# Experts in seven tiles of 128 tokens instead of eight of 112, with the rows closed, normed and routed inside the second attention

### Which function is being tuned?

```python
x = x + tanh(g_xattn[0]) * L0_xattn(layernorm(x), ctx)
x = x + tanh(g_ffn[0]) * L0_ffn(layernorm(x))
x = x + tanh(g_xattn[1]) * L1_xattn(layernorm(x), ctx)   # ends with ctx_rows @ Wo + bo
x = x + tanh(g_ffn[1]) * L1_ffn(layernorm(x))

# L1_ffn, on flat [896, 256]
logits = flat @ router_w.T                      # 32 experts
scores = sqrt(softplus(logits))
_, idx = top_k(scores + expert_bias, 4)
topv = take_along_axis(scores, idx, axis=1)
topv = topv / (topv.sum(axis=-1, keepdims=True) + 1e-20)
out = sum over experts e of p[:, e] * clamped_swiglu(flat, wg[e], wu[e], wd[e])
out = out + clamped_swiglu(flat, shared_gate_w, shared_up_w, shared_down_w)
```

### Which lines change?

The experts work on MTILE = 7 tiles of MT = 128 tokens. The attention's output rows are closed in the same seven tiles, into the layout of the experts. In the attention's last iterations the rows of tiles 0 to 5 are also normed (`row_roots`, `norm_row` on VectorE), turned (`turn_rows` on TensorE, `keep_rows` on ScalarE) and multiplied with the router (`route`); tile 6 follows after its closing, and the logits are copied (`keep_logits`) before the barrier. The router's weights and bias are loaded in the attention. `ExpertRows.context` holds `rawT` and `k_full` of the attention first and the normed rows, their turned copy and the logits later; ten of the experts' gather buffers lie in weights of the attention that are no longer used. In `mix_experts` the norm, the turning and the router product are gone; the chain starts from the logits in SBUF, the shared expert's weights are the first load and the plan the second, and the store of the normed rows waits for nothing. All shapes [112, 8, ...] become [128, 7, ...]; the blocks stay at 59 of 128 slots.

```diff
                      self.filling.rearrange("e p w -> (e p w)")[0:n].rearrange("(p w) -> p w", p=128)).then_inc(self.filled, 16)
     def load_rows(self, sp):
-        sp.dma_start(self.rows[0:TT, :].rearrange("p (n d) -> p n d", n=NTILE), self.x2_d.rearrange("(n p) d -> p n d", p=TT)
-                     ).then_inc(self.rows_loaded, 16)
-def attend_heads(nc, ctxT_in, hw, hc, rn, dkv_d, x2_d, rows, xs, gate, ident, qT):
+        sp.dma_start(self.rows[:, 0:MTILE * D].rearrange("p (n d) -> p n d", n=MTILE),
+                     self.x2_d.rearrange("(n p) d -> p n d", p=MT)).then_inc(self.rows_loaded, 16)
...
+class ExpertRows:
+    def __init__(self, sc, rows, router_wT, expert_bias):
+        self.context = sc.sb("context", [128, 3 * SK])
+        self.xs = rows[:, 0:MTILE * D].rearrange("p (n d) -> p n d", n=MTILE)
+        self.xn_rows, self.xnT_rows = self.context[:, 0:MTILE * D], self.context[:, MTILE * D:MTILE * D + CH * NT]
+        self.xn = self.xn_rows.rearrange("p (n d) -> p n d", n=MTILE)
+        self.xnT = self.xnT_rows.rearrange("p (c t) -> p c t", c=CH)
+        first = MTILE * D + CH * NT
+        self.logits = self.context[:, first:first + MTILE * E].rearrange("p (n e) -> p n e", e=E)
+        self.router, self.bias = sc.sb("router", [128, CH, E]), sc.sb("bias", [MT, E])
...
-    CLOSING = {(NG - 1, 5): 0, (NG - 1, 10): 1, (NG, 1): 2, (NG, 5): 3, (NG, 9): 4, (NG + 1, 1): 5, (NG + 1, 5): 6, (NG + 2, 5): 7}
+    CLOSING = {(NG - 1, 5): 0, (NG - 1, 10): 1, (NG, 1): 2, (NG, 5): 3, (NG, 9): 4, (NG + 1, 1): 5, (NG + 2, 5): 6}
+    EARLY = MTILE - 1
...
-                pe.wait_ge(o_done, 4 * (n + 1))
+                pe.wait_ge(o_done, 2 * (((n + 1) * MT - 1) // S + 1))
                 if n == 0:
                     pe.wait_ge(k_kept, NKT * B)
                 wait(pe, closed_added, n)
                 for c in range(CH):
-                    mm = pe.matmul(kv_ps[0:TT, 0:D], qT[:, c, n * TT:(n + 1) * TT], hc.wo[:, c, :],
+                    mm = pe.matmul(kv_ps[:, 0:D], qT[:, c, n * MT:(n + 1) * MT], hc.wo[:, c, :],
                                    start=(c == 0), stop=(c == CH - 1))
                 mm.then_inc(closed, 1)
+            def turn_rows(tiles, bank):
+                if tiles[0] == 0:
+                    pe.wait_ge(score_kept, 4 * NCH * NG)
+                    pe.wait_ge(dca_kept, NG)
+                pe.wait_ge(row_normed, tiles[-1] + 1)
+                for c in range(CH):
+                    for k, n in enumerate(tiles):
+                        mm = pe.transpose(s_ps[:, bank + c, k * MT:(k + 1) * MT], er.xn[:, n, c * 128:(c + 1) * 128], ident[:, :])
+                    mm.then_inc(row_turned, 1)
+            def route(tiles, kept_rows):
+                pe.wait_ge(row_kept, kept_rows)
+                if tiles[0] == 0:
+                    pe.wait_ge(er.loaded, 32)
+                    kept(NG - 1, NKT - 2)
+                    kept(NG - 1, NKT - 1)
+                bank = t_ps[tiles[0] // EARLY]
+                for n in tiles:
+                    for c in range(CH):
+                        mm = pe.matmul(bank[:, n * E:(n + 1) * E], er.xnT[:, c, n * MT:(n + 1) * MT], er.router[:, c, :],
+                                       start=(c == 0), stop=(c == CH - 1))
+                mm.then_inc(logits_made, 1)
             def make_queries(t):
@@ -1593,6 +1651,15 @@
                         weigh(t - 2, WEIGH_SLOTS.index(j))
                     if (t, j) in CLOSING:
                         close(CLOSING[t, j])
+                    if (t, j) == (NG + 1, NKT - 1):
+                        turn_rows(range(4), 0)
+                    if (t, j) == (NG + 2, 3):
+                        turn_rows(range(4, EARLY), 2)
+                    if (t, j) == (NG + 2, 4):
+                        route(range(4), CH)
+            route(range(4, EARLY), 2 * CH)
+            turn_rows((EARLY,), 0)
+            route((EARLY,), 3 * CH)
         @block.scalar
         def _(act):
@@ -1640,6 +1707,12 @@
                 act.wait_ge(inv_spread, u + 1)
                 wait(act, o_taken, u)
                 act.copy(inv_all[:, :], o_ps[:, 128:128 + TT]).then_inc(inv_kept, 1)
...
+            def keep_rows(fill, tiles, bank):
+                for c in range(CH):
+                    act.wait_ge(row_turned, CH * fill + c + 1)
+                    act.copy(er.xnT[:, c, tiles[0] * MT:(tiles[-1] + 1) * MT], s_ps[:, bank + c, 0:len(tiles) * MT]
+                             ).then_inc(row_kept, 1)
                         keep_values(b, pos)
+                    if (t, j) == (NG + 1, NKT - 1):
+                        keep_rows(0, range(4), 0)
+                    if (t, j) == (NG + 2, 3):
+                        keep_rows(1, range(4, EARLY), 2)
+            keep_rows(2, (EARLY,), 0)
...
                 dve.wait_ge(closed, n + 1)
-                dve.scalar_tensor_tensor(xs[:, n, :], kv_ps[0:TT, 0:D], gate[:, 2:3], xs[:, n, :], ALU.mult, ALU.add
+                dve.scalar_tensor_tensor(er.xs[:, n, :], kv_ps[:, 0:D], gate[:, 2:3], er.xs[:, n, :], ALU.mult, ALU.add
                                          ).then_inc(closed_added, 1)
-                rn.count(dve, xs, n, closed_added, counted, averaged)
+                dve.wait_ge(closed_added, n + 1)
+                dve.bn_stats(er.stats[:, n, :], er.xs[:, n, :]).then_inc(counted, 1)
+                dve.wait_ge(counted, n + 1)
+                dve.bn_aggr(er.mv[:, n, :], er.stats[:, n, :]).then_inc(averaged, 1)
+            def row_roots(lo, hi):
+                own = slice(lo, hi)
+                dve.wait_ge(averaged, hi)
+                roots.link(dve.tensor_scalar(er.rs[:, own], er.mv[:, own, 1], RSQRT, EPS_LN * RSQRT, ALU.mult, ALU.add))
+                rsqrt(roots, er.mv[:, own, 1], er.rs[:, own], er.t1[:, own], er.t2[:, own])
+            def norm_row(n):
+                if n == 0:
+                    dve.wait_ge(kv_made, NKT * B)
+                    dve.wait_ge(scored, NCH * NG)
+                dve.tensor_scalar(er.xn[:, n, :], er.xs[:, n, :], er.mv[:, n, 0:1], er.mv[:, n, 1:2], ALU.subtract, ALU.mult
+                                  ).then_inc(row_normed, 1)
+            def keep_logits(k, tiles):
+                own = slice(tiles[0], tiles[-1] + 1)
+                dve.wait_ge(logits_made, k)
+                bank = t_ps[tiles[0] // EARLY]
+                dve.tensor_copy(er.logits[:, own, :], bank[:, tiles[0] * E:(tiles[-1] + 1) * E].rearrange("p (n e) -> p n e", e=E)
+                                ).then_inc(logits_kept, 1)
             def keep_queries(t):
...
@@ -1843,15 +1945,25 @@
                         keep_keys(projected, pos)
                     if (t, j - 1) in CLOSING:
                         add_closed(CLOSING[t, j - 1])
+                    if (t, j) == (NG + 1, 3):
+                        row_roots(0, EARLY)
+                    if t == NG + 1 and 0 <= j - 5 < EARLY:
+                        norm_row(j - 5)
+                    if (t, j) == (NG + 2, 6):
+                        row_roots(EARLY, MTILE)
+                        norm_row(EARLY)
+            keep_logits(2, range(EARLY))
+            keep_logits(3, (EARLY,))
+MT, MTILE = 128, NT // 128
 SLOT = 128
...
         self.shared_loaded, self.loaded = sc.sem("sh_ld"), sc.sem("ld")
     def load_small(self, sp):
-        router_wT, expert_bias, plan_in = self.small_in
-        sp.dma_start(self.router[:, :, :], router_wT.rearrange("(c p) e -> p c e", p=128)).then_inc(self.small_loaded, 16)
-        sp.dma_start(self.bias[:, :], expert_bias.partition_broadcast(TT)).then_inc(self.small_loaded, 16)
-        sp.dma_start(self.plan[:, :], plan_in).then_inc(self.small_loaded, 16)
         sp.dma_start(self.shared[:, :], self.weights_in[0]).then_inc(self.shared_loaded, 16)
+        sp.dma_start(self.plan[:, :], self.plan_in).then_inc(self.small_loaded, 16)
...
-        TILES = [(NBLK + t) % NS for t in range(NTILE)]
+        TILES = [t for t in ((NBLK + k) % NS for k in range(NS)) if t < MTILE]
...
         def _(pe):
-            pe.wait_ge(ew.small_loaded, 48)
-            turn_tokens(pe, None, xn, xnT, t_ps, ident, xn_ready, turned, turn_kept, turn_kept)
-            pe.wait_ge(turn_kept, 2 * CH)
-            for t in range(NTILE):
-                for c in range(CH):
-                    mm = pe.matmul(logits_ps[0:TT, t * E:(t + 1) * E], xnT[:, c, t * TT:(t + 1) * TT], wr[:, c, :],
-                                   start=(c == 0), stop=(c == CH - 1))
-            mm.then_inc(logits_made, 1)
...
         @block.scalar
         def _(act):
-            turn_tokens(None, act, xn, xnT, t_ps, ident, xn_ready, turned, turn_kept, turn_kept)
-            act.wait_ge(xn_ready, NTILE)
-            act.dma_start(xn_d.rearrange("(n p) d -> p n d", p=TT), xn[:, :, :]).then_inc(x_stored, 16)
+            act.dma_start(xn_d.rearrange("(n p) d -> p n d", p=MT), xn[:, :, :]).then_inc(x_stored, 16)
...
         def _(dve):
             ch = Chain(dve, dve_steps)
```

(115 more changed lines are left out.)

116 lines of the change are left out of this document (56 added, 60 removed).

### What did one profiled run look like?

How to read it: one execution, slowest core, us unless ns; L and a number is a source line. 1 busy time by engine, 2 the same in 40 slices (tenths; PEclk the granted TensorE clock), 3 DMA queues, 4 the chain that set the end, 5 groups by cost and what they waited for, 6 DMA issues and landing times. The chain is left out here.

```text
span 1684.0 us, 35236 instructions
## 1 busy us (share of the span) xinstructions
PE 1538.6 (91%) x12015; PEld 1268.4 (75%) x12015; DVE 1285.1 (76%) x3666; ACT 930.6 (55%) x1728; POOL 883.7 (52%) x771
## 2 busy tenths in 40 slices
PE   7899999999999999889966999999999999976895
PEld 6788888888888888788943677777777777655784
DVE  3388888888888888656656888888888888757555
ACT  3455555555555555443224777777777777732452
POOL 2266555555555554000057777677777765302776
PEclk9999999999999999999988999999999999987898
DMA  6632222333333221181020010000001005017565
GB/s 192 196 85 75 75 74 74 81 92 87 80 80 86 74 74 26 33 298 32 1 82 19 22 39 21 21 21 21 22 22 38 21 21 189 21 48 293 147 184 150
DMA packets 93298, 135.39 MB, mean 80 GB/s; under 512 B 13552, under 2 KB 73488, under 8 KB 93040
## 3 DMA queue, kind: packets, MB, share of 16 engines
q1 hardware_dynamic: 83280, 114.02, 22.6%
q0 software_dynamic: 4368, 11.41, 2.6%
q10 hardware_dynamic: 5520, 8.26, 1.3%
HBM read 107.92 MB, written 33.48 MB: 84 GB/s over the span
## 5 line engine op out<-in xcount | busy, mean ns | idle before, releaser
L580 ACT CAST a_pT_hi<-a_t 125x512 fp32r<-125x512 f32 x336 | 175.3, 595 | 278.5 <-PE a_t L529 278.5
L1506 PEld LDWEIGHTS a_t<-ident,a_probs 112*125 112x125 f32 x1536 | 205.1, 188 | 74.0 <-issue 44.8
L628 DVE CUSTOM_DVE_ANT_0 a_probs<-a_s,cx_mask_add 128x500 f32<-128x500 f32 x336 | 217.0, 674 | 46.8 <-issue 46.7
L1506 PE MATMUL a_t<-ident,a_probs 112*125 112x112 f32 x1536 | 238.7, 281 | 5.3 <-ACT a_pT L1623 2.4
L1718 DVE TENSOR_SCALAR_CACHE_REDUCE a_probs<-a_s 112x500 f32<-112x500 f32 (+1 forms) x384 | 234.6, 667 | 4.5 <-PE a_s L1483 3.6
L641 DVE TENSOR_TENSOR a_pT_lo<-a_t,a_pT_hi 125x512 fp32r<-125x512 f32 x336 | 210.9, 683 | 11.4 <-ACT a_pT_hi L580 11.1
L1631 ACT ACTIVATE a_probs<-a_probs,a_row_min 112x1484 f32<-112x1484 f32 x128 | 197.4, 1542 | 0.0
L1623 ACT COPY a_pT<-a_t 125x448 f32<-125x448 f32 x192 | 102.2, 532 | 160.3 <-PE a_t L1506 160.3
L42 POOL TENSOR_TENSOR cx_cT_hi<-cx_rawT,cx_ones 128x1500 fp32r<-128x1500 f32 x16 | 43.0, 2689 | 272.7 <-DMA cx_raw<-in_ctx 272.7
L602 ACT ACTIVATE a_probs<-a_probs,a_row_min 128x1500 f32<-128x1500 f32 x112 | 175.6, 1568 | 15.4 <-DVE a_row_min L633 15.4
L529 PEld LDWEIGHTS a_t<-ident,a_probs 128*125 128x125 f32 x1344 | 163.5, 187 | 11.0 <-ACT a_probs L602 2.8
(11 more groups left out here) (364 smaller groups left out, 3688.5 us busy)
## 6 DMA issues: line engine op xcount, KB each, us to landing
ew_routed<-in_expert_w SPq DMA_DIRECT2D x4, 3072.0 KB, 25.3
cx_rawT<-in_ctxT SPq DMA_DIRECT2D x16, 750.0 KB
cx_raw<-in_ctx SPq DMA_DIRECT2D x16, 750.0 KB
a_rawT<-in_ctxT SPq DMA_DIRECT2D x16, 750.0 KB, 4.3
y_d<-in_expert_w SPq DMA_DIRECT2D x1, 7552.0 KB, 26.3
y_d<-mx_y SPq DMA_DIRECT2D x59, 128.0 KB
cx_q_raw<-q_d SPq DMA_DIRECT2D x16, 448.0 KB, 13.8
c_raw<-o_d SPq DMA_DIRECT2D x8, 896.0 KB, 10.7
```

What stands on the lines that cost most here:

```text
L580: act.copy(pT_hi[unit][:, 4 * f:4 * f + 4, r * RT:(r + 1) * RT], t_ps[f][0:KT, :].rearrange("p (k t) -> p k t", t=RT)).then_inc(turn_hi, 1)
L628: ins = dve.tensor_tensor_reduce(probs[s % 2][:, keys], s_ps[c][:, 0:CK], cx.mask_add[p][:, keys], -SCALE, BIG, ALU.add, ALU.min, part_min ...
L1506: mm = pe.transpose(bank[0:KT, r * TT:(r + 1) * TT], probs[u % 2][:, r, j * KT:(j + 1) * KT], ident[0:TT, 0:TT])
```

### How long did it take before?

| what | value |
|---|---|
| time of the profiled execution, and its span | 1685.78 us, 1684.0 us |
| TensorE, VectorE, ScalarE, GpSimd busy over the span | 91%, 76%, 55%, 52% |
| last variance of the attention ends, first instruction of the experts | 1506.2 us, 1507.3 us |
| shared expert on TensorE, first to last product | 1522.45 to 1542.88 us |
| load of the shared expert's weights, from issue to landing | 4.5 us |
| store of the normed rows (896 KB) beside the weight loads, issue to landing | 14.1 us |
| 1507.3 to 1523.1 us: TensorE busy, granted clock | 10.10 of 15.80 us, 0.50 |
| 1523.1 to 1542.9 us: VectorE busy, granted clock, DMA | 18.25 of 19.80 us, 0.89, 414 GB/s |
| 1542.9 to 1563.8 us: TensorE and VectorE busy | 5.08 and 15.58 of 20.90 us |
| 1563.8 to 1645.0 us (the blocks): TensorE busy | 81.15 of 81.20 us |
| 1645.0 to 1684.0 us (the last gathers and sums) | GpSimd 23.83 of 39.00 us |

### Faster or slower?

Run time went down by 0.58%.

The changed kernel took 1676.68 us, the median of 5 runs (1675.01 to 1677.07), against 1685.44 us, the median of 5 runs of the kernel before. The ratio is 0.9942, with a 95% interval of 0.9928 to 0.9957: 8.8 us faster by the medians. The profiled execution after had a span of 1673.7 us, 10.3 us under the 1684.0 us before, so the steps read in the two traces add up to 1.5 us more than the medians differ by.

A forecast was written before the change was run, and what follows sets the result against it. Between attention and blocks, latency bounds: VectorE's serial chain beside the shared expert; in the blocks TensorE is full. Blocks 5.5 us earlier and 3.7 us at the end sum to -9; 1 us of stalls leaves -8: 1678 us, range 1672 to 1684.5.

The forecast's parts named there:

- its terms for the shape: Seven tiles of 128: 1 us of the shared expert's 20, some 1.3 us before the first block, 3.7 us of gathers.
- The 15.6 us between barrier and routing chain: Behind the barrier: the routing chain's first link can start right there, which removes about 15.6 us.
- Part of them moves ahead of the barrier: End of the attention: router products and the last tile's steps make the barrier 8 us later, 3 + 5 us.
- their delay of that closing: TensorE before the barrier: the first four tiles' router products, sixteen records of about 0.2 us, delay the last closing 3 us.
- The other part: Last tile before the barrier: root, norm, turn, copy, route and copy take 5 us.
- Another part is lost to the shared expert: TensorE behind the barrier: shared expert ends 24 us behind it, 5 us after the choices; the counts wait.
- From the counts to the first block: Between counts and first block: 20.9 us, of which smaller operations save some 1.3 us.
- The end: GpSimd's path at the end: three gathers of 0.93 + 0.30 us fall away, 3.7 us saved.
- Stalls in the attention: In the attention: about 1 us of new stalls, turning the sum of -9 into -8.
- The way to slower: Shared weights land 14 us behind the barrier, products delay the attention's turns 3 us: 1690 us; slower given 0.04.

### Why was the prediction right, and which of its terms were off?

The barrier is the point where the attention ends and the experts begin; times behind it count from the experts' first instruction. The counts are the small products on TensorE that give the routing chain the number of tokens of each expert; they follow the shared expert in TensorE's order.

The prediction was 1678 us, 1672 to 1684.5; measured were 1676.68 us against 1685.44 before. The main cause of the 8.8 us is that two savings, not one, outweigh a later barrier and a later shared expert: the norm, the turning and the router product no longer stand between barrier and routing chain, and every step on seven tiles is shorter than on eight. With the seven tiles alone, and those three steps left behind the barrier, the kernel took 1680.04 us, 5.1 us under its kernel before (1685.13 us in the same comparison); the move gives the other 3.4 us by the medians, and 5.2 us by the steps of the two profiled executions from the last output row of the attention on (169.24 against 174.40 us). By the medians the shape of the tiles is the larger part. The forecast had it so too: its terms for the shape (1, 1.3 and 3.7 us) were 6 of the 8 us.

Point by point:

- **The 15.6 us between barrier and routing chain are gone.** The forecast said so, and the chain's first link (`mx_z`) went from 15.80 to 0.03 us behind the first instruction of the experts.
- **Part of them moves ahead of the barrier.** Forecast: 8 us. Measured: 5.6 us from the last output row on (3.49 us before, 9.13 after), 6.3 us from the start of the span. This is the term that was most mis-sized, and within it the router products that stand ahead of the last tile's closing on TensorE: 3 us were forecast for their delay of that closing, and it was 1.1 us (row done at 1504.46, closing begun at 1505.58). They were priced at 0.2 us for each of 16 records, from a row at the lower of TensorE's clock levels. Inside the attention the granted clock was 1.00, and 16 records took 1.87 us, 0.12 us each. They had also begun at 1503.90, before the row that the closing waits for was done, so part of them filled idle time. With the products put behind the closing, the stretch from the row to the barrier was 7.77 us instead of 9.13. The other part, root, norm, turn, copy, route and copy of the last tile, was forecast at 5 us and measured at 4.6: the barrier was 1.12 us behind the last variance before, and 5.67 us after.
- **Another part is lost to the shared expert.** The forecast was that it ends 24 us behind the barrier, 5 us behind the choices of the router, and that the counts wait for it. The counts began 23.95 us behind the barrier and 6.1 us behind the choices, and VectorE waited 5.72 us. The wait was foreseen; that the 24 us came out to a tenth was luck. The forecast had a start at 5 us and 19 us of work, one less than before; measured were a start at 3.6 us and 20.3 us from the first product to the counts. The us that the seven tiles save was there with the seven tiles alone (19.2 us), and was lost again here: GpSimd, which clips each tile, stood at its casts of the plan until the plan had landed, 6.4 us behind the barrier, and began its first clip at 7.6. The forecast had priced no wait for the plan. With the plan alone loaded in the attention the counts came 2.1 us earlier, with the shared weights as well 3.4 us earlier, where this stretch differs by 0.5 us between two executions of the same instructions.

  The plan's 293.5 KB took 6.0 us to land here, behind the 384 KB of the shared weights and beside the 896 KB store of the normed rows; with the seven tiles alone, issued ahead of both, the same load took 4.2 us. The Trainium skill, "DMA: Bandwidth & Descriptors", section "Anatomy of one DMA — SWDGE (gpsimd) path", gives a transfer a fixed part of about 2.0 us beside its bytes, for transfers that GpSimd issues. The trace before agrees for one that SyncE issues: the 32 KB of the router's weights took 1.8 us. A fixed part is the same in both loads of the plan, so it doesn't make the difference between 6.0 and 4.2 us; which neighbour makes it, no run shows.
- **From the counts to the first block.** Forecast: 1.3 us less by smaller operations. Measured from the counts to the first gather: 1.75 us less (16.60 to 14.85). The forecast's own terms (24 us, and 20.9 less 1.3) add up to 43.6 us from the barrier to the first block, which it rounded to 43; measured were 43.0. As the barrier was less late than forecast, the first block came 7.2 us earlier, not 5.5.
- **The end.** Forecast: three gathers, 3.7 us less. Measured: 3.1 us between the starts of the first and the last gather behind the last stored block (29.58 to 26.50). The pitch of a gather rose from 1.23 to 1.25 us with 128 rows instead of 112, and three of the last seven took 1.20 to 1.28 us instead of 0.95, where before one of the last eight took 1.22; with the router products later there was one such gather, and the same stretch took 25.93 us. The wait for the last stored block ahead of these gathers was 2.65 us instead of 1.23. One gather less stands before it, but with the router products later, and as many gathers, it was 1.37, so that doesn't explain it alone.
- **Stalls in the attention.** Forecast: 1 us. The last output row came 0.6 us later, at 1504.46 instead of 1503.84, but that row lies anywhere between 1503.3 and 1506.6 us in the six profiled executions, so this term is neither shown nor refuted.
- **The way to slower** (1690 us) needed the shared weights to land 14 us behind the barrier. They were issued first and landed in 3.6 us; the store of the normed rows beside them landed in 7.7 us.

In sum, by the two profiled executions: -15.8 us between barrier and chain, +6.3 for the later barrier, -2.0 for VectorE's chain up to the choices (17.8 us instead of 19.75), +6.0 for the counts (6.1 us behind the choices instead of 0.1), -1.75 from the counts to the first gather. That makes -7.2 at the first block, and -3.1 behind it: -10.3 us. By the medians it is -8.8. Against these steps the forecast of -8 was too small, mostly by one term: 9 us of delay and stalls ahead of the barrier, of which 6.3 came. The end, 0.6 us too large, made up for little of that. That the time was met within 1.3 us is owed in part to the medians, which differ by 1.5 us less than the two traces.

### What carries over to other kernels?

When work is taken from a serial stretch, look at what else was running beside that stretch: here the shared expert had kept pace with the routing chain when both started together, and once the chain could start without the norm and the router product, the shared expert set the time, paced in part by the plan, whose landing had held nothing back on GpSimd before. Price short operations by rows at the clock they will run at: the same kind of router product cost 0.22 us a record behind the barrier and 0.12 us in the attention. Before loads are put in an order, read which engine waits for each one in its own program order: GpSimd needed the plan before the weights did it any good.

### What did the runs show of the hardware?

The router product took nearly twice the time behind the barrier. With the seven tiles alone, 28 matmul records of 128x32 took 6.18 us there, 0.22 us each, at a granted clock of 0.50, which is 1.2 GHz, after TensorE had stood idle for 7.6 us and then turned the rows for 3.6 us; inside the attention, at a granted clock of 1.00, which is 2.4 GHz, 16 of them took 1.87 us, 0.12 us each. The stretches of the kernel with seven tiles alone (us; busy us of TensorE, its weight loads, VectorE, ScalarE, GpSimd; granted clock, DMA share, GB/s):

```profile
1508.50:1513.70 5.20, 0.00 (x0) 0.00 (x0) 3.95 (x17) 0.00 (x0) 0.55 (x3) 0.50 0.55 135
1513.70:1517.90 4.20, 3.58 (x14) 2.57 (x14) 0.00 (x0) 2.13 (x4) 0.75 (x3) 0.50 1.03 395
1517.90:1524.10 6.20, 6.19 (x29) 6.19 (x30) 0.00 (x0) 0.00 (x0) 0.00 (x0) 0.50 1.03 405
```

and of the changed kernel:

```profile
1500.00:1503.80 3.80, 3.80 (x76) 3.18 (x75) 0.94 (x2) 1.76 (x4) 0.00 (x0) 1.00 0.02 4
1503.80:1507.60 3.80, 3.73 (x31) 3.51 (x29) 1.36 (x4) 0.65 (x2) 0.00 (x0) 1.00 0.00 0
```

The Trainium skill, "TensorE: Matmul & The Clock Gate", section "Part 1: The HAM clock gate", says that the throttled clock is the default state and activity releases it. These rows agree: 0.50 behind the idle stretch, 1.00 in the busy one.
